# Fills between two convolutions in place of a bias, split value products, and moved weight splits in an audio tower

## The chip, the cores and the metric

The kernel runs on one core of one Trainium2 chip. The metric is the device time of one execution in microseconds (us). Five engines work beside each other and wait for one another through semaphores: TensorE (PE, its weight loads PEld), VectorE (DVE), ScalarE (ACT), GpSimd (POOL) and SyncE (SP), which issues most DMAs.

## The reference

64 clips of 750 samples go through five convolutions with exact GELU, rotary embedding and an RMS norm, then one transformer layer: attention with 32 heads of 32 over the 5 frames of a clip, and a mixture of 8 experts with the best 2 of each token. What matters here, cut:

```python
h = _gelu(_conv1d(x, w1, b1, stride=8, pad=7))       # 1 -> 32 channels
h = _gelu(_conv1d(h, w2, b2, stride=4, pad=3))       # 32 -> 64
h = _gelu(_conv1d(h, w3, b3, stride=5, pad=4))       # 64 -> 256, 5 frames
h = _gelu(_conv1d(h, w4, b4, stride=1, pad=1, groups=GROUPS))
h = _gelu(_conv1d(h, w5, b5, stride=1, pad=0))       # 256 -> 256
...                                                  # rotary, then RMS norm
qkv = _layernorm(h) @ w_qkv                          # 256 -> 3 * 1024
attn = softmax((q @ k.T) * scale); out = (attn @ v) @ w_out + b_out
h = h + (out - mu) / sqrt(var + EPS) * ln_gamma + ln_beta
h = h + ffn(_layernorm(h))                           # 8 experts, squared ReLU, top 2
```

## The kernel before, in words

Tokens stand in three "stacks" of 128 slots (320 real tokens, six clips to a group of 30, four groups to a stack). Every engine has its own instruction list, written out by hand; order within an engine is the order in the code, and semaphores order the engines among each other.

**Convolutions** (TensorE lines 458 to 523). `keep_warm(n, bank)` issues n products of zeros, 512 columns wide, whose result nobody reads: fills. `WARM` gives four counts: before conv1, between conv1 and conv2, before the first turn, behind it. Conv1 is 8 products on 23 rows each, four beside each other; ScalarE writes its GELU in four parts (lines 795 to 806). `bias(2)` writes the bias of conv5's third stack into its bank, one row deep; conv2 follows in four groups (3, 3, 4 and 2 frames), each behind its part of conv1's GELU; conv3 waits for all four GELUs of conv2. float32 products count as two records in the profile.

**xT and the projections** (lines 525 to 563, 624 to 643). Weights and activations of the projections are split into a high and a low part of a reduced float32 type, and a product is three: high by high, high by low, low by high (`product`). For each stack, VectorE computes rotary, moments and the normalized `xn` (lines 1152 to 1167), with roots from GpSimd; TensorE turns `xn` (`turn`); ScalarE copies the turned bank to `xT_hi`; VectorE writes `xT_lo`, the rest. `split_ready(n)` waits for both parts of n stacks. The order behind the first turn is `before_units`: value products of stack 0 first half, turn of stack 1, value second half, value of stack 1, turn of stack 2, value of stack 1, the four q and k products of the first head pair (`qk(0)`), value of stack 2. The projections use three banks in turn: the stack 2 value product takes the bank of the first k product, and `copied` makes it wait for that product's copies, two quadrants by ScalarE (line 866), two by VectorE (line 1179, `k_copy`).

**Weight splits.** The qkv weights come in six pieces of 512 columns. VectorE rounds each (`round_qkv`, line 1096) and takes the rest (`rest_qkv`, line 1101), both 128 x 1024. Pieces 0 to 3 in this order serve the value products and the first half of q and k; pieces 4 and 5 serve the head pairs from the third on. All are done ahead of rotary but the rest of piece 5, which stands between xT_lo of stack 1 and xn of stack 2. GpSimd waits for all six rests (line 1001) before it zeroes the pads of the attention's result; ahead of that it does the roots (lines 963 to 983), two mask copies and the copy of `sel_s` (lines 994 to 999).

Of the kernel before, what the change touches and what calls it, by code (L numbers as in the profile page):

```python
# [26 lines left out]
P = 128  # L27
# [3 lines left out]
KC = DIM // P  # L31
# [31 lines left out]
BANK = 512  # L63
# [22 lines left out]
AHEAD = 2  # L86


WARM = (6, 1, 11, 3)
TAIL_WARM = (2, 1, 5, 2)  # L90
RAW_SLOTS, SPLIT_SLOTS = 4, 3
ECOLS = KC * HIDDEN + HK * DIM
# [14 lines left out]
def unit_of(u):  # L107

    p, s = ORDER[u]
    return s, p, min(Q4, GROUPS - Q4 * s)  # L110


def build(nc, xw, small, w2, w3, w45, rows, consts, w_qkv, w_out, W1, W2, out):
    with ExitStack() as ctx:
        def sb(name, shape, dt=F32, life=ctx):
            return life.enter_context(nc.sbuf_tensor(name, shape, dt))

        def sem(name):
            return ctx.enter_context(nc.semaphore(name))
# [22 lines left out]
        with ExitStack() as early:  # L142
            qkv_hi = sb("qkv_hi", [P, KC, 3 * INNER], F32R, life=early)
            qkv_lo = sb("qkv_lo", [P, KC, 3 * INNER], F32R, life=early)
# [41 lines left out]
        xT_hi = sb("xT_hi", [P, KC, SLOTS], F32R)  # L186
        xT_lo = sb("xT_lo", [P, KC, SLOTS], F32R)
# [23 lines left out]
        ps = ctx.enter_context(nc.psum_tensor("ps", [P, 8, BANK], F32))  # L211
# [4 lines left out]
        ld_small, ld_b5, ld_w2, ld_w45 = sem("ld_small"), sem("ld_b5"), sem("ld_w2"), sem("ld_w45")  # L216
# [6 lines left out]
        const_ready, prob_zero = sem("const_ready"), sem("prob_zero")  # L223
# [15 lines left out]
        xn_ready, xT_mm, xT_high, xT_low = sem("xn_ready"), sem("xT_mm"), sem("xT_high"), sem("xT_low")  # L239
# [62 lines left out]
        def piece_of(it):  # L302
            if it[0] == "v":
                return 4 + it[2]
            return (0 if it[0] == "q" else 2) + it[1] // 4
# [72 lines left out]
        def product(pe, dst, pairs, start=True, stop=True):  # L378

            for i, ((w_hi, w_lo), (x_hi, x_lo)) in enumerate(pairs):  # L380
                pe.matmul(dst, w_hi, x_hi, start=(start and i == 0), stop=False)  # L381
                pe.matmul(dst, w_hi, x_lo, start=False, stop=False)  # L382
                last = pe.matmul(dst, w_lo, x_hi, start=False, stop=(stop and i == len(pairs) - 1))  # L383
            return last

        def att_copy(dst, u):

            s, p, quads = unit_of(u)
            d = dst[:, 2 * p:2 * p + 2, P * s:P * (s + 1)].rearrange("p c (q i) -> p q c i", q=Q4)
            a = ps[:, PV_BANK:PV_BANK + Q4, 0:SCOLS].rearrange("p q (c t) -> p q c t", t=GT)  # L390
            return d[:, 0:quads, :, 0:GT], a[:, 0:quads]
# [60 lines left out]
        def _(pe):  # L452
            def keep_warm(n, bank, columns=BANK):

                for _ in range(n):
                    pe.matmul(ps[:, bank, 0:columns], zeros[:, 0:P], zeros[:, 0:columns], start=True, stop=True)  # L456

            pe.wait_ge(zeros_ready, 1)
            keep_warm(WARM[0], 7)

            for i in range(PAIR):
                pe.wait_ge(ld_x[i], 16)
                first = C2 + SET * CLIPS * i
                for r in range(SETS):
                    x_rows = slice(32 * r, 32 * r + WINDOW)
                    n = CLIPS * min(SET, BLOCKS - SET * r)
                    mm = pe.matmul(ps[C2 * i:C2 * (i + 1), r, 0:n], xw_s[x_rows, 0:C2], xw_s[x_rows, first:first + n],
                                   start=True, stop=True)
                    if i == PAIR - 1:
                        mm.then_inc(conv1_mm, 1)  # L470
            def bias(s):

                pe.matmul(ps[:, CONV5_BANK[s], 0:DIM], ones_s[:], b5_s[:], start=True, stop=False)

            pe.wait_ge(const_ready, 1)
            pe.wait_ge(ld_b5, 16)
            bias(2)
            keep_warm(WARM[1], 6)

            pe.wait_ge(ld_w2, 16)  # L480
            h1_blocks = h1[:].rearrange("p (w b) -> p w b", b=CLIPS)
            for c, (q0, q1) in enumerate(C2_PAIRS):
# [3 lines left out]
                for b in range(2):  # L486
                    for odd in range(PARITIES):
                        at = 2 * q0 + odd + b
                        mm = pe.matmul(ps[C2 * odd:C2 * (odd + 1), CONV2_BANK[c], 0:CLIPS * (q1 - q0)], w2_s[:, b, :],  # L489
                                       h1_blocks[:, at:at + 2 * (q1 - q0) - 1:2, :], start=(b == 0), stop=(b == 1))  # L490
                mm.then_inc(conv2_mm, 1)

            pe.wait_ge(pad_zero, 2)
            pe.wait_ge(conv2_act, SETS)
            for m in range(KC):
                pe.wait_ge(ld_w3[m], 16)
                dst = ps[:, 2 + m, 0:FRAMES * CLIPS].rearrange("p (t b) -> p t b", b=CLIPS)
                for odd in range(PARITIES):
                    for j in range(PAIRS):
# [3 lines left out]
                        mm = pe.matmul(dst[:, odd::2, :], w3_s[rows_, m, odd, j, :],  # L503
                                       h2[rows_, first:first + S3 * (frames - 1) + 1:S3, :],
                                       start=(j == 0), stop=(j == PAIRS - 1))
# [3 lines left out]
            for m in range(KC):  # L509
                pe.wait_ge(conv3_act, m + 1)  # L510
                for j in range(3):
                    mm = pe.matmul(ps[:, 4 + m, 0:FRAMES * CLIPS], w4_s[:, m, j, :], h3[:, m, j:j + FRAMES, :],  # L512
                                   start=(j == 0), stop=(j == 2))
# [5 lines left out]
            for s in range(STACKS):  # L519
                for k in range(KC):  # L520
                    mm = pe.matmul(ps[:, CONV5_BANK[s], 0:DIM], h4[:, k, P * s:P * (s + 1)], w5_s[:, k, :],
                                   start=False, stop=(k == KC - 1))
# [9 lines left out]
            def split_ready(n):  # L532
                pe.wait_ge(xT_high, n)
                pe.wait_ge(xT_low, n)
# [7 lines left out]
            def project(some):  # L542
                for it in some:
                    i = item_at[it]
                    piece = piece_order.index(piece_of(it)) + 1
                    pe.wait_ge(qkv_high, piece)
                    pe.wait_ge(qkv_low, piece)
                    bank = proj_bank(i)
                    same = [j for j in range(i) if proj_bank(j) == bank]
                    if same:  # L550
                        copied(same[-1])
                    if it[0] == "v":
                        _, s, half = it
                        at = 2 * INNER + half * BANK
                        mm = product(pe, ps[:, bank, :],
                                     [((xT_hi[:, k, P * s:P * (s + 1)], xT_lo[:, k, P * s:P * (s + 1)]),
                                       (qkv_hi[:, k, at:at + BANK], qkv_lo[:, k, at:at + BANK])) for k in range(KC)])
                    else:
                        at = (0 if it[0] == "q" else INNER) + it[1] * P
                        mm = product(pe, ps[:, bank, 0:TOK],  # L560
                                     [((qkv_hi[:, k, at:at + P], qkv_lo[:, k, at:at + P]),
                                       (moving(xT_hi, k), moving(xT_lo, k))) for k in range(KC)])
                    mm.then_inc(proj_mm, 1)
# [60 lines left out]
            pe.wait_ge(ld_consts, 16)  # L624
            keep_warm(WARM[2], 6)
            turn(0, 0, 0)
            keep_warm(WARM[3], 6)
            split_ready(1)

            def fill(steps):  # L630
                for what, arg in steps:
                    if what == "turn 1":
                        turn(0, arg, arg)
                    elif what == "out":
                        out_project(arg)
                    else:
                        if arg[0][0] == "v":
                            split_ready(arg[0][1] + 1)
                        else:
                            split_ready(STACKS)  # L640
                        project(arg)

# [419 lines left out]
        def _(dve):  # L1062
# [29 lines left out]
            def round_qkv(n):  # L1092

                a = slice(BANK * piece_order[n], BANK * (piece_order[n] + 1))
                dve.wait_ge(ld_qkv[piece_order[n]], 16)
                dve.tensor_copy(qkv_hi[:, :, a], qkv_raw[:, :, a]).then_inc(qkv_high, 1)

            def rest_qkv(n):
                a = slice(BANK * piece_order[n], BANK * (piece_order[n] + 1))
                dve.wait_ge(qkv_high, n + 1)  # L1100
                dve.tensor_tensor(qkv_lo[:, :, a], qkv_raw[:, :, a], qkv_hi[:, :, a].bitcast(F32), ALU.subtract)\
                   .then_inc(qkv_low, 1)
# [9 lines left out]
            for part, at in ((cos_n, 0), (sin_n, 16)):  # L1112
                dve.tensor_tensor(part.rearrange("p (h d) -> p h d", d=16), table[:, None, at:at + 16].broadcast_to([P, 16, 16]),
                                  rows_s[:, ROW_NORM, :].rearrange("p (h d) -> p h d", d=16), ALU.mult).then_inc(table_n, 1)
            for n in (2, 3, 4):
                round_qkv(n)
                rest_qkv(n)
            round_qkv(5)

            def rope_products(s):  # L1120
                dve.wait_ge(conv5_act, s + 1)
# [25 lines left out]
            def turned(n, s, bank):  # L1147
                dve.wait_ge(xT_high, STACKS * n + s + 1)
                dve.tensor_tensor(turned_to(xT_lo, n, s), turned_ps(n, s, bank), turned_to(xT_hi, n, s).bitcast(F32),
                                  ALU.subtract).then_inc(xT_low, 1)  # L1150
# [11 lines left out]
            rope_sum(2)  # L1162
            moments(1, 2, ropa, rope_y, 3)
            turned(0, 1, 1)
            rest_qkv(5)
            normalize(1, 2)
            turned(0, 2, 2)

            def k_copy(steps):

# [217 lines left out]
            for i in (0, 2):  # L1388
                n = min(P, REAL - P * i)
# [83 lines left out]
```

## Time and profile before

| | us |
|---|---|
| median of 3 runs | 163.79 (162.19 to 164.05) |
| the profiled execution | 163.44 |
| its span, first to last instruction | 161.6 |
| TensorE busy / weight loads / VectorE / ScalarE / GpSimd | 151.9 / 126.7 / 102.4 / 89.2 / 72.9 |

Busy times are those of the span, and engines overlap; a busy TensorE is not one at its peak, because products are pipelined and a record overlaps the next. The chain that ended last is the better guide: followed back from the last instruction, at each step to what released it. "issue" in it is time in which the engine waited for nothing that the profile shows. The mean granted TensorE clock over the span is 0.985 of the full one.

### The profile page before, as it was taken

How to read it: one execution, taken by the hardware profiler on the slowest of the kernel's cores; microseconds unless marked ns; L12 is line 12 of the kernel's file. 1: busy time of each engine (PE TensorE's matmuls, PEld its weight loads, DVE VectorE, ACT ScalarE, POOL GpSimd, SP SyncE). 2: the span in 40 equal slices, each digit the busy share in tenths (PEclk: the TensorE clock that was granted, in tenths of full speed). 3: DMA queues.
4: the chain of work that ended last, by engine and by line, in shares of the span. 5: the costliest groups of instructions: out<-in, count | busy, mean ns of one | idle time of the engine just before them, and what ended most of it. 6: DMA issues, size and time to landing. Idle time of an engine off the chain costs nothing.

```text
span 161.6 us, 4446 instructions
## 1 busy us (share of the span) xinstructions
PE 151.9 (94%) x1706; PEld 126.7 (78%) x1706; DVE 102.4 (63%) x258; ACT 89.2 (55%) x210; POOL 72.9 (45%) x99
## 2 busy tenths in 40 slices
PE   7989999899999999999977899999999999999991
PEld 2368765579677878877755599999879999999990
DVE  2967968753656774766799656278776657475501
ACT  3557149346766672756751134777679778293411
POOL 8800003486399611226986328720197791533000
PEclk9999999999999999999999987999999999999998
DMA  6998912996000061000008001870026000000002
GB/s 165 330 396 281 383 39 77 370 368 225 6 2 4 4 230 33 4 4 4 4 0 261 4 0 8 277 239 0 2 33 230 0 2 4 0 0 0 4 0 81
DMA packets 10902, 16.47 MB, mean 102 GB/s; under 512 B 705, under 2 KB 6658, under 8 KB 10882
## 3 DMA queue, kind: packets, MB, share of 16 engines
q1 hardware_dynamic: 10592, 16.00, 29.6%
q8 instruction: 14, 0.23, 0.6%
q10 hardware_dynamic: 290, 0.18, 0.4%
q14 instruction: 6, 0.05, 0.1%
HBM read 15.86 MB, written 0.33 MB: 100 GB/s over the span
## 4 chain that ended last, share of the span: by engine, by line
PE 69%; DVE 10%; ACT 8%; POOL 7%; issue 4%; DVEq 0%; ACTq 0%
PE ps L381 11%; PE ps L383 10%; PE ps L382 10%; PE ps L720 4%; PE ps L718 4%; PE ps L717 4%; PE ps L503 4%; PE ps L600 3%; PE ps L581 3%; ACT hid_hi L932 3%; PE ps L489 2%; PE ps L456 2%; PE ps L512 2%; POOL exp_lo L1024 2%; ACT relu L933 1%
## 5 line engine op out<-in xcount | busy, mean ns | idle before, releaser
L1024 POOL TENSOR_TENSOR exp_lo<-raw,exp_hi 128x512 fp32r<-128x512 f32 x26 | 33.8, 1324 | 22.4 <-ACT exp_hi L893 21.6
L932 ACT ACTIVATE hid_hi<-relu 128x320 fp32r<-128x320 f32 x32 | 14.9, 465 | 13.7 <-DVE relu L1354 10.5
L381 PE MATMUL ps<-xT_hi,exp_hi 128*128 128x320 f32 (+2 forms) x66 | 21.5, 326 | 0.2
L382 PE MATMUL ps<-xT_lo,exp_hi 128*128 128x320 f32 (+2 forms) x66 | 20.9, 317 | 0.0
L383 PE MATMUL ps<-xT_hi,exp_lo 128*128 128x320 f32 (+2 forms) x66 | 20.9, 316 | 0.0
L717 PE MATMUL ps<-hid_hi,exp_hi 128*128 128x320 f32 x64 | 20.0, 312 | 0.2
L720 PE MATMUL ps<-hid_hi,exp_lo 128*128 128x320 f32 x64 | 19.8, 309 | 0.0
L718 PE MATMUL ps<-hid_lo,exp_hi 128*128 128x320 f32 x64 | 19.8, 309 | 0.0
L893 ACT ACTIVATE exp_hi<-raw 128x512 fp32r<-128x512 f32 x32 | 19.0, 619 | 0.0
L1363 DVE TENSOR_TENSOR hid_lo<-ps,hid_hi 128x320 fp32r<-128x320 f32 x24 | 11.8, 492 | 7.8 <-ACT ps L933 7.6
L1016 POOL TENSOR_TENSOR prob<-prob,ssum 128x240 f32<-128x240 f32 x12 | 8.1, 677 | 16.2 <-DVE ssum L1212 16.2
L381 PEld LDWEIGHTS ps<-xT_hi,exp_hi 128*128 128x128 f32 x66 | 13.0, 197 | 1.0 <-DVE hid_lo L1363 1.0
L382 PEld LDWEIGHTS ps<-xT_lo,exp_hi 128*128 128x128 f32 x66 | 13.1, 198 | 0.0
L383 PEld LDWEIGHTS ps<-xT_hi,exp_lo 128*128 128x128 f32 x66 | 13.0, 197 | 0.0
L1354 DVE SCALAR_TENSOR_TENSOR relu<-ps,share 128x320 f32<-128x320 f32 x24 | 11.4, 485 | 2.4 <-PE ps L383 2.3
L717 PEld LDWEIGHTS ps<-hid_hi,exp_hi 128*128 128x128 f32 x64 | 12.0, 188 | 0.7 <-issue 0.4
L718 PEld LDWEIGHTS ps<-hid_lo,exp_hi 128*128 128x128 f32 x64 | 12.0, 188 | 0.0
L720 PEld LDWEIGHTS ps<-hid_hi,exp_lo 128*128 128x128 f32 x64 | 12.0, 188 | 0.0
L1193 DVE TENSOR_REDUCE smax<-ps 128x8 f32<-128x240 f32 x12 | 4.9, 408 | 10.8 <-PE ps L581 10.8
L381 PE MATMUL ps<-xT_hi,qkv_hi 128*128 128x330 f32 x32 | 11.2, 351 | 0.0
L866 ACT ACTIVATE kbd<-ps 32x330 f32<-32x330 f32 x22 | 9.7, 440 | 2.1 <-PE ps L383 1.9
L456 PE MATMUL ps<-zeros 128*128 128x512 bf16 x31 | 9.5, 435 | 1.2 <-DVE zeros L1063 1.2
(176 smaller groups left out, 359.2 us busy)
## 6 DMA issues: line engine op xcount, KB each, us to landing
raw<-in_W SPq DMA_DIRECT2D x16, 512.0 KB, 7.0
qkv_raw<-in_w_qkv SPq DMA_DIRECT2D x6, 512.0 KB, 11.3
w_s<-in_w SPq DMA_DIRECT2D x3, 640.0 KB, 6.3
raw<-in_w_out SPq DMA_DIRECT2D x1, 1024.0 KB
rows_s<-in_rows SPq DMA_DIRECT2D x1, 384.0 KB, 12.4
xw_s<-in_xw SPq DMA_DIRECT2D x1, 256.0 KB, 2.7
xw_s<-in_xw SPq DMA_DIRECT2D x1, 224.0 KB, 3.0
consts_s<-in_consts SPq DMA_DIRECT2D x1, 170.0 KB, 12.4
```

The source lines that it names most:

```text
L381: pe.matmul(dst, w_hi, x_hi, start=(start and i == 0), stop=False)
L382: pe.matmul(dst, w_hi, x_lo, start=False, stop=False)
L383: last = pe.matmul(dst, w_lo, x_hi, start=False, stop=(stop and i == len(pairs) - 1))
L456: pe.matmul(ps[:, bank, 0:columns], zeros[:, 0:P], zeros[:, 0:columns], start=True, stop=True)
L717: pe.matmul(dst, w_hi, x_hi, start=False, stop=False)
L718: pe.matmul(dst, w_hi, x_lo, start=False, stop=False)
L720: mm = pe.matmul(dst, w_lo, x_hi, start=False, stop=last)
L893: act.activation(dst[:, a], raw[:, j % RAW_SLOTS, a], ACT.Copy).then_inc(raw_high, 1)
L932: act.activation(hid_hi[:, n % (2 * HK), :], relu[:, n % (2 * HK), :], ACT.Square).then_inc(hid_high, 1)
L1024: pool.tensor_tensor(exp_lo[:, slot, a], raw[:, j % RAW_SLOTS, a], exp_hi[:, slot, a].bitcast(F32), ALU.subtract).then_inc(raw_low_pool, 1)
L1354: dve.scalar_tensor_tensor(out=relu[:, n % (2 * HK), :], in0=up_at(n), scalar=0.0, in1=share[:, e % 2, :], op0=ALU.max, op1=ALU.mult).then ...
L1363: dve.tensor_tensor(hid_lo[:, n % (2 * HK), :], square_at(n), hid_hi[:, n % (2 * HK), :].bitcast(F32), ALU.subtract).then_inc(hid_low, 1)
```

## The change

`WARM` goes from (6, 1, 11, 3) to (6, 5, 9, 2). `bias(2)` with its two waits moves from between conv1 and conv2 to behind conv2. A value product no longer waits for both parts of its xT at once: it waits for the high part, issues the products of the high part with both parts of the weight, then waits for the low part and issues the rest. On VectorE the rest of piece 4 and the rounding of piece 5 move from ahead of rotary, and the rest of piece 5 from between the second xT and the third xn, all three to behind the third xT_lo.

```diff
-WARM = (6, 1, 11, 3)
+WARM = (6, 5, 9, 2)
...
+        def product_high(pe, dst, pairs):
+
+            for i, ((w_hi, w_lo), (x_hi, x_lo)) in enumerate(pairs):
+                pe.matmul(dst, w_hi, x_hi, start=(i == 0), stop=False)
+                pe.matmul(dst, w_hi, x_lo, start=False, stop=False)
+
+        def product_rest(pe, dst, pairs):
+
+            for i, ((w_hi, w_lo), (x_hi, x_lo)) in enumerate(pairs):
+                last = pe.matmul(dst, w_lo, x_hi, start=False, stop=(i == len(pairs) - 1))
+            return last
...
-            pe.wait_ge(const_ready, 1)
-            pe.wait_ge(ld_b5, 16)
-            bias(2)
             keep_warm(WARM[1], 6)
...
                 mm.then_inc(conv2_mm, 1)
 
+            pe.wait_ge(const_ready, 1)
+            pe.wait_ge(ld_b5, 16)
+            bias(2)
             pe.wait_ge(pad_zero, 2)
             pe.wait_ge(conv2_act, SETS)
...
-                        mm = product(pe, ps[:, bank, :],
-                                     [((xT_hi[:, k, P * s:P * (s + 1)], xT_lo[:, k, P * s:P * (s + 1)]),
-                                       (qkv_hi[:, k, at:at + BANK], qkv_lo[:, k, at:at + BANK])) for k in range(KC)])
+                        pairs = [((xT_hi[:, k, P * s:P * (s + 1)], xT_lo[:, k, P * s:P * (s + 1)]),
+                                  (qkv_hi[:, k, at:at + BANK], qkv_lo[:, k, at:at + BANK])) for k in range(KC)]
+                        pe.wait_ge(xT_high, s + 1)
+                        product_high(pe, ps[:, bank, :], pairs)
+                        pe.wait_ge(xT_low, s + 1)
+                        mm = product_rest(pe, ps[:, bank, :], pairs)
...
             keep_warm(WARM[3], 6)
-            split_ready(1)
...
-                        if arg[0][0] == "v":
-                            split_ready(arg[0][1] + 1)
-                        else:
+                        if arg[0][0] != "v":
                             split_ready(STACKS)
...
-            for n in (2, 3, 4):
+            for n in (2, 3):
                 round_qkv(n)
                 rest_qkv(n)
-            round_qkv(5)
+            round_qkv(4)
...
-            rest_qkv(5)
             normalize(1, 2)
             turned(0, 2, 2)
+            rest_qkv(4)
+            round_qkv(5)
+            rest_qkv(5)
```

## Rows read from the trace of the kernel before

**Rows 1.** Page, chain that ended last, share by engine.

```profile
PE 69%; DVE 10%; ACT 8%; POOL 7%; issue 4%; DVEq 0%; ACTq 0%
```

**Rows 2.** Chain in order of time, 0 to 13 us: start us, us, what.

```profile
1.17 2.74 PE ps L456 x6
...
5.92 1.15 PE ps L473 x2
7.07 0.54 PE ps L456
7.61 3.94 PE ps L489 x32
11.54 0.52 issue
```

**Rows 3.** Timeline of TensorE: start us, us, engine, line, operation, tiles, count, idle before.

```profile
7.91 0.85 PE L489 MATMUL ps<-h,w_s 128*64 128x192 f32 x4
...
9.83 0.63 PE L489 MATMUL ps<-h,w_s 128*64 128x192 f32 x4
...
21.73 1.13 PE L473 MATMUL ps<-b_s,ones_s 1*128 1x256 f32 x4
...
25.48 2.54 PE L456 MATMUL ps<-zeros 128*128 128x512 bf16 x11
...
28.24 0.81 PE L456 MATMUL ps<-zeros 128*128 128x512 bf16 x3
```

**Rows 4.** Chain in order of time, 26 to 42 us.

```profile
27.50 0.41 DVE xn L1144
...
29.29 0.35 issue
...
35.97 0.24 PE ps L381
...
39.89 0.23 PE ps L381
...
41.79 0.50 ACT h L843
```

**Rows 5.** Timeline of ScalarE, conv1's last GELU and the first xT.

```profile
8.04 0.40 ACT L806 ACTIVATE h<-ps,small_s 128x192 f32<-128x192 f32 x1
...
28.44 0.38 ACT L847 ACTIVATE xT_hi<-ps 128x256 fp32r<-128x256 f32 x1 [0.32 <-PE ps L529]
```

**Rows 6.** Timeline of VectorE, 20 to 42 us.

```profile
21.98 0.69 DVE L1096 CAST qkv_hi<-qkv_raw 128x1024 fp32r<-128x1024 f32 x1
24.37 0.43 DVE L1124 TENSOR_TENSOR ropa<-x,hb 128x256 f32<-128x256 f32 x1 [1.70 <-ACT x L834]
...
30.07 0.41 DVE L1144 TENSOR_SCALAR xn<-ropa,mv,rstd 128x256 f32<-128x256 f32 x1
...
32.54 1.22 DVE L1101 TENSOR_TENSOR qkv_lo<-qkv_raw,qkv_hi 128x1024 fp32r<-128x1024 f32 x1
33.67 0.41 DVE L1144 TENSOR_SCALAR xn<-ropa,mv,rstd 128x256 f32<-128x256 f32 x1
35.29 0.42 DVE L1149 TENSOR_TENSOR xT_lo<-ps,xT_hi 128x256 fp32r<-128x256 f32 x1 [1.21 <-ACT xT_hi L847]
38.00 1.02 DVE L1179 COPY kbd<-ps 32x330 f32<-32x330 f32 x2 [2.29 <-PE ps L383]
```

**Rows 7.** Timeline of GpSimd, 30 to 42 us.

```profile
36.17 0.39 POOL L995 CAST maskk_s<-consts_s 128x240 bf16<-128x240 f32 x1
...
36.86 1.04 POOL L999 CAST sel_s<-consts_s 128x1024 fp32r<-128x1024 f32 x1
```

**Rows 8.** Instructions of lines 966 and 1231: ns min/median/max, first and last start.

```profile
L966 POOL TENSOR_TENSOR rstd<-var,power x9: 550/551/1404, 32.8 to 91.1; 128x1 f32<-128x1 f32 x9
...
L1231 DVE TENSOR_TENSOR exp_lo<-raw,exp_hi x6: 639/662/1772, 71.8 to 104.1; 128x512 fp32r<-128x512 f32 x6
```

**Rows 9.** Windows: us, busy by engine (count), granted clock, DMA share, GB/s.

```profile
95.40:98.70 3.30, 3.30 (x14) 3.30 (x13) 2.90 (x16) 0.95 (x3) 2.00 (x2) 0.50 0.00 0
```

## The prediction

> **What bounds the kernel now.** The first view is the chain that ended last: TensorE holds 69% of it, VectorE 10%, ScalarE 8%, GpSimd 7% [rows 1]. So a change pays where TensorE gets shorter work, or where it stands still. This one edits only the first 40 us, and there I read the chain piece by piece [rows 2]: up to 12 us it is all TensorE, with six fills, conv1, the bias row of conv5's third stack, one fill, conv2, then 0.52 us of waiting for the last GELU before conv3.
>
> The second thing to see is the clock. The granted clock of a window reads 1.00 here too, but the instructions tell the level: six 512-column fills take 2.74 us at the start, 11 of them 2.54 us at 25 us [rows 2, 3], so a fill costs about 0.43 us in the first place (the last one's tail left out) and 0.22 in the second: 1.2 and 2.4 GHz. It is still the low level at 7.9 us, where four conv2 records need 0.85 us, and it changes about when the four of 9.83 us run (0.63 us) [rows 3]. Everything before about 10 us runs at half speed.
>
> The third view is the chain from 27 to 42 us, xT and the projections [rows 4]. The lower part of the first xT is there at 29.29 us, 0.35 us later TensorE begins the first value product, and from there to 41.3 us it hardly stands still. That stretch ends in the value product of stack 2 (from 39.89 us, six steps of 0.23), behind whose copy ScalarE scales h at 41.79 us and the attention starts; so its end moves everything that follows.
>
> **Part 1, fills for the bias.** Out of the gap between the convolutions go the bias, 1.15 us, and one fill, 0.54 us [rows 2]; in come five fills at 0.43 us, 2.13 us. At the low clock conv2 starts 0.44 us later. If the clock rises at the same moment, 0.44 us of low-clock work is left over for the high clock, where it takes 0.22 us: conv2 ends at 11.76 us instead of 11.54. The bias now follows conv2. Four such records took 1.13 us at the high clock [rows 3], so its two take 0.55 us; they lie in the 0.52 us in which TensorE waited for the GELU [rows 2]. Cost 0 to 0.1 us; without that cover it would be the 0.55. Its two waits (the ones row, the load of b5) were met at 5.92 us already and hold nothing. Sum of part 1: **+0.2 us**; bounds -2.5 (first rival) and +0.5 (the clock rises only after conv2).
>
> **Part 2, fewer fills around the first turn.** Of 11 fills from 25.48 us two go. The 11 end about when xn does, 27.91 us [rows 3, 4], so nine leave TensorE idle for 0.43 us in front of the same wait: zero. The third fill behind the turn must go for part 3 to pay: three from 28.24 us hold TensorE to about 28.9, two to 28.67 [rows 3].
>
> **Part 3, higher products first.** xT_hi of stack 0 is there at 28.82 us, xT_lo at 29.29 [rows 5, 4]. The value product now waits for the first only. With the same 0.36 us behind the wait it starts at 29.18 instead of 29.64; its four higher products take 0.92 us, and by then the lower part is there. The work is the same six products in another order; the second wait per item (six items) stands behind queued products and costs nothing. The next turn needs the second xn, written by VectorE until 30.48 us [rows 6], and TensorE gets there at 30.56. So the whole 0.46 us arrives.
>
> **Part 4, the moved splits.** Before, pieces 4 and 5 were rounded and piece 4's rest was taken by 22.67 us, and VectorE then stood idle 1.70 us until x5 came [rows 6]: moving those two away frees nothing. Piece 5's rest is another matter: 1.22 us at 32.54, right in front of the third xn, which starts at 33.67 us [rows 6]. Without it that xn starts near 32.5, when its root is there, and the third turn is ready before TensorE wants it. With part 3 the third xT_lo is done at about 35.16 us instead of 35.71 [rows 6], and the first q product, at 35.97 in the chain [rows 4], comes about **0.55 us earlier**.
>
> Now what is queued behind the splits on VectorE. After that xT_lo come 1.22 + 0.69 + 1.22 us; with the overlap of neighbours about 3.0 us, from 35.1 to 38.1. Behind them wait the two quadrant copies of the first k, 1.02 us, at 38.00 us before, with VectorE idle for 2.29 us ahead of them [rows 6]. They could start at 37.45 now but start at 38.1 and end at 39.1. They empty the bank of the stack 2 value product. TensorE, which could begin that at 39.34, waits for them and begins about 0.5 us behind their end (0.35 for the wait, as at 29.29, and the chain's count), at 39.6: **0.25 us of the 0.55 is given back** even so. GpSimd's zeroing of the att pads waits for the last split too, but is wanted only behind the attention's first unit; pieces 4 and 5 are used from its fourth unit on.
>
> And the splits can be disturbed. GpSimd has two mask copies (0.4 us at most) and the 1.04 us copy of sel in that very stretch [rows 7]. A root that it does in 0.55 us took 1.40 us when piece 5's rest ran on VectorE, and a split of 0.64 us on VectorE took 1.77 us in one case beside a GpSimd split [rows 8]. So the two exclude each other, and a mask copy that gets in between adds its length to VectorE's row: one makes the 0.3 us that is left zero, both make it 0.3 us late. Bounds of parts 3 and 4 together: -0.55 (no cover lost) and +1.2 (second rival). I take **0.0**, one mask copy, the middle of the three cases with rows.
>
> The Trainium skill ("SBUF — State Buffer", section "SBUF: two separate sides") calls what the two engines share an exclusive lock, held for a whole instruction by whichever starts first; the two long instructions agree. By that rule with GpSimd first each time, the result would be the second rival.
>
> **Sum.** The profiled execution took 163.44 us, its span 161.6 and 1.8 around it; it lies 0.35 below the median of the three runs, 163.79, and inside their 162.19 to 164.05. 163.44 + 0.2 + 0.0 = **163.6 us**: no change.
>
> **Rivals.**
>
> *The fills raise the clock earlier.* If five fills do for the clock what a bias row and one fill did not, it rises before conv2. Conv2's twelve frames took 3.94 us [rows 2], 2.4 of them low: 0.45 us a frame low, 0.22 high, 2.7 us in all. Fills half at the high clock end near 7.3 and conv2 near 10.0; at the earliest it ends at 9.0, bound by conv1's last GELU, done at 8.44 us [rows 5], with two frames behind it. Against 11.54 that is -1.5 to -2.5; I take -1.7, nearer the first: 161.7 us. For it: the low level lasted through conv1 and the bias although TensorE hardly stood idle. Against it: the fills change only what ran for a microsecond ahead of the stretch that did raise the clock. The Trainium skill ("TensorE: Matmul & The Clock Gate", section "What's actually happening") says that activity releases a throttle, at a moment that differs between runs. The rows agree that it rose under sustained work; by that rule part of the runs would come out as in this rival.
>
> *VectorE's row decides (slower).* GpSimd's sel copy gets in before the last split, beside both mask copies. The splits then end near 39.6 us, the k copies at 40.6, and TensorE starts the stack 2 value product at 41.1 against 39.89: 163.44 + 0.2 + 1.2 = 164.8 us. It decides from the point where the k copies end later than about 39.4. For it: the roots are no longer held up for 0.85 us (1.40 less 0.55), so the mask and sel copies come earlier and meet the splits. Against it: GpSimd must win three times.
>
> *The clock falls for want of fills.* 0.65 us less filling stands around the first turn. At 95.4 us the granted clock was 0.50 for 3.3 us [rows 9], which loses up to 1.65 us; such a fall near 30 us gives 163.6 + 1.65 = 165.3 us. Against it: the gap that opens is 0.43 us, and part 3 closes the next. If the fall at 95.4 is missing in other runs, it takes 1.65 us off either kernel and says nothing of the change.
>
> **Chances.** Forecast 0.60 (its own range 162.9 to 164.2), clock earlier 0.20, VectorE's row 0.14, clock falls 0.04, other 0.02. Eight in ten lie from 161.7 to 164.8 us, from the first rival to the second. 2% is 3.3 us, about what a measurement of this kernel can tell from no change; no case reaches it alone. Faster 0.03 (an earlier clock and no fall at 95 us together), within 0.95, slower 0.02.
>
> **What will show it.** Conv2 starting near 8.0 us and the bias ending as conv3 begins (part 1); four records of conv2's first group at 0.85 us, or well under it (first rival); the first value product at 29.2 us plus part 1's shift (part 3); no split between the second xT_lo and the third xn, the first k's VectorE copies directly behind the last split, TensorE idle in front of the stack 2 value product (part 4). If that product comes over 0.5 us earlier, measured from conv2's end, part 4 is wrong; if the first q product does not come 0.55 us earlier, part 3 is.

## The result, and the profile after

Over 20 runs of each, the changed kernel takes 162.90 us (159.81 to 164.06) and the kernel before 163.61 (161.88 to 166.64). The ratio is **0.9856 [0.9818, 0.9895]**, 1.4% faster where I had forecast no change. It compares only the executions of each kernel within 1.5% of its fastest, 9 of 21 of the changed kernel and 13 of 20 of the one before; over all runs the means are 162.24 and 163.80, 1.0% apart, and the medians 0.4%. The profiled execution took 163.45 us, against 163.44 before.

So the two profiled executions are equal, and the difference lies in executions that no first profile showed. I first read what I had predicted from. The page's chain by engine, answering to [rows 1]:

```profile
PE 68%; DVE 10%; ACT 8%; POOL 7%; issue 4%; DVEq 0%; ACTq 0%
```

The chain from 0 to 48 us (start us, us, what), answering to [rows 2, 4]; L468 are fills, L479 conv1, L498 conv2, L485 the bias, L389 a value product:

```profile
1.17 2.74 PE ps L468 x6
3.91 2.21 PE ps L479 x7
6.13 2.25 PE ps L468 x5
8.38 3.27 PE ps L498 x32
11.65 0.62 PE ps L485 x2
12.27 0.85 PE ps L515 x4
...
27.67 0.42 DVE xn L1156
...
29.00 0.13 issue
29.14 0.47 PE ps L389
...
39.71 0.47 PE ps L389
...
41.86 1.31 ACT h L855 x3
```

Conv2 ends at 11.65 us (11.54 before), the bias behind it ends as conv3 begins, the first value product starts at 29.14 instead of 29.64, and ScalarE scales h, where the attention starts, at 41.86 against 41.79. VectorE from 32 to 41 us (start, us, engine, line, operation, tiles, idle before), answering to [rows 6]:

```profile
32.60 0.41 DVE L1156 TENSOR_SCALAR xn<-ropa,mv,rstd 128x256 f32<-128x256 f32 x1 [0.47 <-POOL rstd L995]
34.83 0.42 DVE L1161 TENSOR_TENSOR xT_lo<-ps,xT_hi 128x256 fp32r<-128x256 f32 x1 [1.81 <-ACT xT_hi L859]
35.17 1.22 DVE L1113 TENSOR_TENSOR qkv_lo<-qkv_raw,qkv_hi 128x1024 fp32r<-128x1024 f32 x1
36.30 0.78 DVE L1108 CAST qkv_hi<-qkv_raw 128x1024 fp32r<-128x1024 f32 x1
37.12 1.28 DVE L1113 TENSOR_TENSOR qkv_lo<-qkv_raw,qkv_hi 128x1024 fp32r<-128x1024 f32 x1
38.43 2.07 DVE L1193 COPY kbd<-ps 32x330 f32<-32x330 f32 x4
```

The third xn starts 1.07 us earlier, the three splits fill the gap ahead of the k copies, and the copies follow the last split without a pause. GpSimd in the same stretch, answering to [rows 7]:

```profile
35.25 1.29 POOL L1006 CAST maskq_s<-consts_s 128x128 bf16<-128x128 f32 x1
36.48 0.85 POOL L1007 CAST maskk_s<-consts_s 128x240 bf16<-128x240 f32 x1
...
37.64 1.66 POOL L1011 CAST sel_s<-consts_s 128x1024 fp32r<-128x1024 f32 x1
```

The half-clock spell of [rows 9] is there as well, 0.6 us earlier (window us, busy by engine, granted clock, DMA share, GB/s):

```profile
91.90:94.70 2.80, 2.23 (x20) 2.08 (x19) 1.19 (x5) 0.32 (x1) 0.00 (x0) 1.00 0.00 0
94.80:98.10 3.30, 3.30 (x15) 3.30 (x14) 2.60 (x19) 1.20 (x4) 1.33 (x2) 0.50 0.00 0
98.20:100.10 1.90, 1.90 (x15) 1.90 (x14) 1.65 (x1) 0.88 (x2) 1.90 (x2) 1.00 0.05 9
```

### The profile page after: what moved, and what is told of

Its sections match the earlier page's. It is cut to its first block, busy times and chain, and to the rows that moved or that the text cites. A ratio compares the mean times of both kernels' runs of the same rounds, so it can differ in the third digit from the quotient of the medians.

```text
span 161.7 us, 4439 instructions
## 1 busy us (share of the span) xinstructions
PE 152.1 (94%) x1704; PEld 126.4 (78%) x1707; DVE 102.4 (63%) x258; ACT 89.2 (55%) x210; POOL 74.2 (46%) x99
## 4 chain that ended last, share of the span: by engine, by line
PE 68%; DVE 10%; ACT 8%; POOL 7%; issue 4%; DVEq 0%; ACTq 0%
PE ps L381 9%; PE ps L382 8%; PE ps L383 8%; PE ps L732 4%; PE ps L729 4%; PE ps L730 4%; PE ps L515 4%; PE ps L615 4%; PE ps L468 3%; PE ps L596 3%; ACT hid_hi L944 3%; PE ps L498 2%; PE ps L524 2%; PE ps L389 2%; POOL exp_lo L1036 2%
## 5 line engine op out<-in xcount | busy, mean ns | idle before, releaser
L381 PE MATMUL ps<-xT_hi,exp_hi 128*128 128x320 f32 (+2 forms) x66 | 21.4, 324 | 0.2
L381 PEld LDWEIGHTS ps<-xT_hi,exp_hi 128*128 128x128 f32 x66 | 13.0, 198 | 1.0 <-DVE hid_lo L1377 1.0
L381 PE MATMUL ps<-xT_hi,qkv_hi 128*128 128x330 f32 x32 | 11.2, 351 | 0.0
L468 PE MATMUL ps<-zeros 128*128 128x512 bf16 x29 | 9.8, 474 | 1.3 <-DVE zeros L1075 1.2
```

## The experiments

Seventeen runs, of which the traces turned out to matter as much as the times: each shows when the clock rose (conv2's duration tells it), when the attention starts, and whether there is a spell at half clock.

| kernel (trace) | conv2 us | ACT scales h at us | span us | spell at half clock |
|---|---|---|---|---|
| before / after | 4.01 / 3.34 | 41.79 / 41.86 | 161.6 / 161.7 | 3.4 us at 95 / the same |
| e1 / e3 | 3.63 / 3.54 | 42.08 / 41.91 | 162.3 / 161.9 | 3.4 at 95 / the same |
| e2 / e4 | 2.82 / 2.82 | 39.39 / 40.22 | 157.8 / 158.8 | none / none |
| e5 / e6 | 2.82 / 2.82 | 41.19 / 40.56 | 161.5 / 162.2 | 3.4 at 95 / 6.8 at 93 |
| e7 / e8 | 3.38 / 2.82 | 41.68 / 38.82 | 160.0 / 157.2 | none / none |
| e9 / e10 | 4.14 / 2.82 | 41.94 / 40.56 | 160.3 / 162.2 | none / 6.8 at 74 |
| e11 / e12 | 5.39 / 2.82 | 43.15 / 38.80 | 161.5 / 157.2 | none / none |
| e13 / e14 | 2.82 / 4.13 | 40.58 / 41.34 | 158.9 / 159.7 | none / none |
| e15 / e16 | 5.35 / 2.82 | 43.06 / 40.05 | 164.8 / 158.4 | 6.8 at 95 / none |
| e17 | 2.82 | 39.94 | 160.4 | 3.4 at 94 |

Without a spell the span is the start of the attention plus 118.4 us within about 0.2. In e15 and e17 1.1 us of added fills come on top. Conv2's time in the table is by its records, up to 0.07 us more than in the chain. The runs were taken on five chips (e1 to e4; e5 to e8; e9 to e12; e13 to e15; e16 and e17). On these the kernel before had means of 163.19 to 163.93 us and lowest times of 160.49 to 161.99, so lowest times from different chips are a weak comparison.

**e1, the fills alone** (part 1 without the rest).

```diff
-WARM = (6, 1, 11, 3)
+WARM = (6, 5, 11, 3)
...
-            bias(2)          # with its two waits, ahead of conv2
+            bias(2)          # with its two waits, behind conv2
```

> Part 1 alone: five fills between conv1 and conv2, the bias behind conv2; fills of 11 and 3 around the first turn, value products and splits as before. Clock theory (the fills bring TensorE's full clock on earlier in part of the runs): fast runs 1.5 to 2.3 us below before, ratio 0.986 to 0.991. Work theory (the gain is in xT and the projections): 0.2 us above before, ratio 1.001.

164.11 us, 1.0115 [1.0065, 1.0165]: a little slower, where the theory of an earlier clock wanted it faster. That theory falls as the cause of the gain. The ratio, 1.9 us, is too large as the price of part 1: it rests on 11 of 30 executions of before, those near its lowest of 160.54, and on 10 of 12 of e1. The means, 163.99 against 163.75, differ by 0.24 us, about the 0.2 of part 1's sum, and e10 below finds 0.1 between the lowest times.

**e2, the rest alone** (parts 2 to 4; the bias and one fill ahead of conv2 as before).

```diff
-WARM = (6, 5, 9, 2)
+WARM = (6, 1, 9, 2)
```

> Parts 2 to 4 alone: the bias and one fill stay between conv1 and conv2; fewer fills around the first turn, split value products and moved splits as after. Clock theory: within 0.3 us of before, ratio 0.998 to 1.001. Work theory: 1.5 to 2.3 us below before, ratio 0.986 to 0.991.

162.22 us, 0.982 [0.9759, 0.988], mean 162.38 against 163.75 of before. The gain is in parts 2 to 4. The trace shows an execution of another kind; its chain to 10 us, with L501 conv2, and VectorE at the last early split and rotary:

```profile
5.32 0.62 PE ps L485 x2
5.94 0.32 PE ps L468
6.26 0.15 issue
6.41 2.82 PE ps L501 x32
```

```profile
20.67 0.69 DVE L1108 CAST qkv_hi<-qkv_raw 128x1024 fp32r<-128x1024 f32 x1
22.04 0.43 DVE L1136 TENSOR_TENSOR ropa<-x,hb 128x256 f32<-128x256 f32 x1 [0.69 <-ACT x L846]
```

Here the full clock is up before the bias (two records 0.62 us, 1.15 in [rows 2]), conv2 takes 2.82 us instead of 3.94 and ends at 9.23, and rotary follows x at once, 2.3 us earlier than in [rows 6].

**e3, the changed kernel again**, no edit, for another trace.

> The changed kernel once more, for another execution's trace and more times. Clock theory: its runs fall into groups some 2 to 3 us apart, and in an execution of the fast group the four records of conv2's first group take well under 0.85 us. Work theory: conv2's first group as slow as in the first trace, and the gain behind 27 us.

162.54 us, 0.9874 [0.9796, 0.9952]. Its trace is again one with conv2 at 3.54 us, so it tells nothing of the early clock.

**e4, one split moved** (after, with the rest of piece 4 and the rounding of piece 5 ahead of rotary again).

```diff
-            for n in (2, 3):
+            for n in (2, 3, 4):
...
-            round_qkv(4)
+            round_qkv(5)
...
-            rest_qkv(4)
-            round_qkv(5)
```

> The changed kernel with only the rest of piece 5 moved behind the third xT_lo; the rest of piece 4 and the rounding of piece 5 stay ahead of rotary. Both theories: the first k's copies no longer stand behind the splits, so the stack 2 value product starts 0.4 to 0.55 us earlier behind conv2's end, and fast runs come 0.3 to 0.5 us below after, ratio to before 0.982 to 0.984 if after is at 0.986.

161.80 us, 0.9906 [0.9861, 0.9952], mean 161.62. The best are 160.19 to 160.78, 0.4 to 0.9 behind the best of after, not below it as expected: with the early clock these two splits do hold rotary (x is there at 22.71 us, rotary starts at 23.39). That they are free was my step; it holds only when the clock rises later. The mean is 0.6 us below after's all the same; 9 of 12 executions had no spell.

**e5, the kernel before again**, no edit, for a trace with the early clock.

> The kernel before once more, for another execution's trace. Early-clock theory (in part of the executions TensorE's full clock comes during conv1, the convolutions end some 2.3 us earlier, and VectorE's splits of pieces 4 and 5 then hold up rotary): if the clock rises before conv2 here, the first rotary product starts directly behind the rounding of piece 5, near 23.4 us, with VectorE idle for less than 0.2 us ahead of it, 1.3 us later than the 22.04 of the kernel with parts 2 to 4. Products theory (the split value products carry the gain): VectorE idle there for about 0.7 us or more, as in that kernel.

163.57 us, 1.0035 [0.9981, 1.009]. The trace is the wanted one. VectorE at the same place as in [rows 6]:

```profile
23.11 0.69 DVE L1096 CAST qkv_hi<-qkv_raw 128x1024 fp32r<-128x1024 f32 x1
23.71 0.42 DVE L1124 TENSOR_TENSOR ropa<-x,hb 128x256 f32<-128x256 f32 x1
```

The 1.70 us of idle time are gone: rotary waits for the rounding of piece 5.

**e6, the splits alone** (before, with part 4).

```diff
-            for n in (2, 3, 4):
+            for n in (2, 3):
...
-            round_qkv(5)
+            round_qkv(4)
...
-            rest_qkv(5)
             normalize(1, 2)
             turned(0, 2, 2)
+            rest_qkv(4)
+            round_qkv(5)
+            rest_qkv(5)
```

> The kernel before with only the three splits moved behind the third xT_lo; bias, fills and value products as before. Early-clock theory: in mean 0.7 to 1.4 us below before, the fastest executions near 160.0 us. Products theory: within 0.3 us of before.

162.92 us, 1.0027 [0.9982, 1.0071], mean 163.62: no gain, a miss for the theory that the splits alone carry it.

**e7, more fills in the tail** (after, to take the spell near 95 us away).

```diff
-TAIL_WARM = (2, 1, 5, 2)
+TAIL_WARM = (2, 3, 5, 4)
```

> The changed kernel with four more fills (two and two) in the idle stretches of TensorE between attention and the experts. If the fall to half clock near 95 us is what parts executions near 160 from those near 163.5 us, executions with a mean granted clock of 0.99 or less become rarer than the 20 of 27 of the changed kernel, and the median falls by 1 to 2 us below it; if the two groups come from the rise of the clock alone, the share and the median stay within 0.5 us.

159.70 us (159.50 to 161.84), 0.9874 [0.9815, 0.9934], mean 160.09; the mean granted clock was at least 0.998 in all six. The stretch in which after had its spell (columns as above):

```profile
94.00:97.50 3.50, 3.50 (x27) 3.50 (x27) 2.57 (x20) 1.64 (x5) 0.94 (x2) 1.00 0.00 0
```

With four more fills, about 0.9 us, the clock stayed up. The mean fell by 2.15 us against the changed kernel's 162.24.

**e8, the last split between the k copies** (after).

```diff
-            rest_qkv(5)
...
-            k_copy(before_units)
+            k_copy([("project", [("k", 0)])])
+            rest_qkv(5)
+            k_copy([("project", [("k", 1)])])
```

> The changed kernel with the rest of piece 5 between the VectorE copies of the first and the second k in place of ahead of both. Both theories: the first k's copies start 0.9 to 1.3 us earlier, the stack 2 value product follows the second k product without a wait, 0.5 us earlier than in the changed kernel from conv2's end, and the median comes 0.4 to 0.8 us below the changed kernel's 162.5 to 162.9.

161.97 us (158.96 to 163.11), 0.9806 [0.9735, 0.9878]. Its attention starts at 38.82 us, the earliest but one of all the traces: what part 4 gives back at the stack 2 value product can be kept.

**e9 to e12, four kernels with the tail fills of e7**, to compare work without the spell: before; before with part 1; parts 2 to 4 alone; and e8's order. Each is the earlier kernel with e7's edit:

```diff
-TAIL_WARM = (2, 1, 5, 2)
+TAIL_WARM = (2, 3, 5, 4)
```

> The kernel before with the four fills between attention and experts and nothing else. Fall theory (most of what was measured between before and after is how often and how long the clock falls near 95 us): no falls, so executions near 160.5 (clock up during conv1) and 162.2 (clock up during conv2), median 161 to 162.2, 1.3 to 2.5 us below before; the changed kernel with these fills, at 159.7, is then 1 to 2 us better by work alone. Work theory (before is slower for its work, the falls are beside the point): within 0.7 us of before.

> Part 1 with the four tail fills. If part 1 costs what the sum said, each group lies 0.1 to 0.3 us above that of before with tail fills; if it brings the clock forward in executions in which it would rise during conv2, that group lies 1 us or more lower, or is rarer.

> Parts 2 to 4 with the four tail fills. Early-clock theory: the group with the clock up during conv1 at 159.5 to 159.7, 1.0 us below before with tail fills; the other group 0 to 0.3 us below. If the sum's zero for parts 3 and 4 held everywhere: both groups as before with tail fills.

> The changed kernel with the rest of piece 5 between the copies of the first two k, and the four tail fills: the version that these runs point to. 0.5 us below the changed kernel with tail fills: fast group 158.9 to 159.1, the other near 161.3, median near 159.2, 4 us below before.

| with tail fills | median us | lowest | ratio to before without them |
|---|---|---|---|
| e9, before | 162.23 | 160.31 | 0.9886 [0.9833, 0.9938] |
| e10, part 1 | 162.06 | 160.40 | 0.9918 [0.9868, 0.9968] |
| e11, parts 2 to 4 | 160.07 | 159.54 | 0.9802 [0.9742, 0.9862] |
| e12, e8's order | **159.10** | 158.98 | 0.9754 [0.9698, 0.9811] |

Part 1 costs 0.1 us between the lowest of e9 and e10, parts 2 to 4 save 0.77 between e9 and e11; the means of these four, 162.18, 162.00, 160.40 and 159.50 us, put the saving at 1.8. e12 beats both kernels, the changed one by 3.8 us in the median, of which 3.2 come with the fills (e7) and 0.6 are left for the order. VectorE in it:

```profile
35.01 1.02 DVE L1192 COPY kbd<-ps 32x330 f32<-32x330 f32 x2 [0.46 <-PE ps L383]
36.06 1.23 DVE L1113 TENSOR_TENSOR qkv_lo<-qkv_raw,qkv_hi 128x1024 fp32r<-128x1024 f32 x1
37.32 1.02 DVE L1192 COPY kbd<-ps 32x330 f32<-32x330 f32 x2
```

The first two copies, which free the bank, now wait for TensorE's k product and not for a split. e11's own trace shows a third moment for the clock (L485 bias, L501 conv2):

```profile
5.97 1.15 PE ps L485 x2
7.12 0.54 PE ps L468
7.66 5.32 PE ps L501 x32
```

All of conv2 ran at the low level, and the execution took 163.39 us, the slowest of its seven.

**e13, e14 and e16, the halves of the gain alone**, with tail fills: e13 is e6 with them; e14, run again as e16, is before with parts 2 and 3.

```diff
-WARM = (6, 1, 11, 3)
+WARM = (6, 1, 9, 2)
...
-                        mm = product(pe, ps[:, bank, :], ...)
+                        pe.wait_ge(xT_high, s + 1)
+                        product_high(pe, ps[:, bank, :], pairs)
+                        pe.wait_ge(xT_low, s + 1)
+                        mm = product_rest(pe, ps[:, bank, :], pairs)
```

> The three splits moved, nothing else, with the four tail fills. Splits theory (rotary no longer waits for VectorE when the clock comes early): fastest group 159.5 to 159.8, 0.6 to 0.9 us below before with tail fills (160.3 to 160.4). Pair theory (without the split value products the time is given back at the k copies): fastest group at 160.1 to 160.4.

> Split value products and the fewer fills around the first turn, splits as before, with the four tail fills. Splits theory: fastest group within 0.2 us of before with tail fills. Products theory: 0.5 to 0.9 us below it. Pair theory: 0.2 to 0.4 us below it.

> Split value products and fewer fills around the first turn, with the tail fills, once more, for executions with an early clock. Pair theory: those near 160.0 to 160.3 (before with tail fills 160.3 to 160.4), because VectorE's splits still hold rotary. Products theory: at 159.5 to 159.8, as with parts 2 to 4 together.

e13: 162.40 us, lowest 160.55, 0.993 [0.9831, 1.0028]. e14: 162.20, lowest 161.48, 1.0011 [0.9947, 1.0076]. e16: 161.54, lowest 160.27, 0.9909 [0.9853, 0.9965]. Against e9's lowest 160.31, the splits alone give -0.24 us (slower) and the products alone 0.04; both together (e11) 0.77. These are single lowest executions from several comparisons, and single traces scatter more: the attention of the kernel before starts at 41.19 us in e5, that of e16 at 40.05. The medians of e13 and e14 lie within 0.2 us of e9's 162.23 too, but that of e16 is 0.7 below it, so that the products alone give nothing is not firm. The traces show each half stopped at the other's wait. e13, VectorE and then TensorE at the stack 2 value product (L381):

```profile
34.42 1.53 DVE L1096 CAST qkv_hi<-qkv_raw 128x1024 fp32r<-128x1024 f32 x1
35.99 1.22 DVE L1101 TENSOR_TENSOR qkv_lo<-qkv_raw,qkv_hi 128x1024 fp32r<-128x1024 f32 x1
37.25 2.07 DVE L1181 COPY kbd<-ps 32x330 f32<-32x330 f32 x4
```

```profile
38.42 0.47 PE L381 MATMUL ps<-qkv_hi,xT_hi 128*128 128x512 f32 x1 [0.87 <-DVE kbd L1181]
```

The rounding took 1.53 us instead of 0.69 and TensorE stood 0.87 us for the copies. e16, VectorE at rotary, with the early clock:

```profile
22.62 0.69 DVE L1108 CAST qkv_hi<-qkv_raw 128x1024 fp32r<-128x1024 f32 x1
23.22 0.42 DVE L1136 TENSOR_TENSOR ropa<-x,hb 128x256 f32<-128x256 f32 x1
```

There rotary is held by the splits again, and the product's gain starts from a late xn.

**e15 and e17, five fills ahead of the attention** (e2 and after), to see whether shifting the tail against the clock decides the spell.

```diff
+            keep_warm(5, 3)      # behind fill(before_units)
```

> Parts 2 to 4 with five fills, 1.1 us, between the stack 2 value product and the attention, no tail fills. Alignment theory (the spell near 95 us depends on when attention ends against the clock): executions with a granted clock of 1.000 fall from 6 of 12 to 0 to 2 of 12, and the mean rises by 1.1 us plus 0.7 to 1.5. Rival (the share hangs on something else in parts 2 to 4): half stay at 1.000 and the mean rises by 1.1.

> The changed kernel with five fills, 1.1 us, between the stack 2 value product and the attention, no tail fills. Alignment theory: the mean rises by 1.8 to 2.6 us over the changed kernel's 162.15, and no more than one execution in ten keeps a granted clock of 1.000 (7 of 27 in the changed kernel). Rival: the mean rises by 1.1 us and a quarter keep it.

e15: 164.12 us, 0.9956 [0.9812, 1.01], mean 163.63. e17: 162.18, 0.9943 [0.9883, 1.0002], mean 163.21. Executions without any spell fell from 6 of 12 (e2) to 1 of 6, and from 7 of 27 (after and e3) to none of 6. The means rose by 1.25 and 0.97 us, of which 1.1 are the fills, less than the 1.8 to 2.6 expected. So the shares speak for the shift and the means don't: not settled.

## Why the prediction was wrong

**What held.** In an execution like the one predicted from, nearly every step did. Conv2 starts at 8.38 us, 0.3 later than the 8.05 that the terms gave, and ends at 11.65 (11.76 predicted); the bias costs about 0.1 us (conv3 starts 0.62 us behind conv2's end, 0.52 before); the first value product starts at 29.14 (29.18, and part 1's shift). The first q product comes 0.47 us earlier (35.35 in TensorE's timeline, against 35.82 there before; predicted 0.55). The k copies sit directly behind the last split, at 38.43 (38.1), and the stack 2 value product is at 39.71 against 39.72 before in the timeline: gain and give-back cancel, the 0.0 that I took. GpSimd's mask copy of [rows 7] was stretched from 0.39 to 0.85 us, the copy of sel from 1.04 to 1.66. The Trainium skill ("SBUF — State Buffer", section "SBUF: two separate sides") calls that an exclusive lock; e13's 1.53 us rounding, beside a 1.71 us copy of sel, agrees.

**What failed, first step: "moving those two away frees nothing".** It rested on VectorE's 1.70 us of idle time in front of rotary [rows 6], in one execution. Where the clock rises by the end of conv1, the convolutions end about 2 us earlier and that slack is gone. This early clock is in 10 of the 19 traces. Of the eight traces with these two splits ahead of rotary, the four in which the clock rose during conv2 have 1.1 to 1.7 us of idle time there (before, e1, e9, e14) and the four with the early clock none (e4, e5, e10, e16); in those, rotary starts 0.5 to 1.0 us behind x.

The earlier x is not all of it. VectorE's splits wait for the loads of the weights, and these landed earliest of all 19 traces in the one that I predicted from. The first rounding and the first x, in before and then in e5:

```profile
10.23 0.69 DVE L1096 CAST qkv_hi<-qkv_raw 128x1024 fp32r<-128x1024 f32 x1 [1.28 <-DMA qkv_raw<-in_w_qkv]
23.95 0.38 ACT L834 ACTIVATE x<-ps 128x256 f32<-128x256 f32 x1 [1.44 <-PE ps L521]
```

```profile
11.87 0.69 DVE L1096 CAST qkv_hi<-qkv_raw 128x1024 fp32r<-128x1024 f32 x1 [2.93 <-DMA qkv_raw<-in_w_qkv]
22.29 0.39 ACT L834 ACTIVATE x<-ps 128x256 f32<-128x256 f32 x1 [1.44 <-PE ps L521]
```

In the other 17 traces that rounding started between 10.80 and 12.01 us. From before to e5 x came 1.65 us earlier and the last rounding ended 1.1 us later; together they turn 1.70 us of idle time into 1.0 us of delay. No run takes the two apart.

By the lowest times, part 3 alone and part 4 alone then give next to nothing (e16, e13): one leaves the splits ahead of rotary, the other still waits for both parts of xT and for the k copies; together they give 0.77 us, the difference of the lowest times of e9 and e11. Where conv2 takes 3.3 to 4.1 us, the sum of zero stands: 41.86, 41.91 and 41.68 us for the attention's start in the changed kernel (after, e3, e7), 41.79 and 41.94 before (before, e9). Products alone start it at 41.34 (e14), so part 4 gives the 0.5 us back, as predicted.

**Second step: the spell at 95 us "says nothing of the change".** The mean granted clock was 1.000 in 6 of the 100 comparison executions of before, and in 7 of 27 of the changed kernel. A spell costs 1.0 to 3.2 us (span less the attention's start less 118.4, in e17 also less its fills: e17 1.0, before 1.4, e5 1.9, e6 3.2). The seven of the changed kernel without one took 159.81 to 160.64 us, whereas nearly all of before's carry one.

How the gain divides between work and spell is not shown. The mean granted clock is 0.982 in the 100 and 0.988 in the 27; an estimate from that difference, 0.65% of the span, gives the spells at most 1.0 of the 1.56 us between the two means. But with the tail's fills the executions without a spell do not come closer together: their means are 162.07 us for before (11 of e9's 12) and 160.09 for the changed kernel (all six of e7). There 5 of e7's six lie at 160.25 or less and only 4 of e9's twelve below 161.5, so the samples seem to differ in how often the clock came early, too; one execution of each was traced.

The fills make the spell rare: 53 of 61 executions with them have a mean clock of 0.995 or more, and 11 of 12 in e9 against none of 23 of the kernel before on the same chip. They do not exclude it: 4 of 6 in e14 and 2 of 6 in e16 stay at 0.984 to 0.989, and e10's trace has a spell at 74 us. Why the change makes it rarer is not shown; that the tail begins at another moment is the guess that e15 and e17 leave open.

**The rivals.** The first, that the fills raise the clock earlier, is not borne out: with fills in place conv2 took 2.82 us in 5 of 9 traces (e4, e8, e10, e12, e17), with the bias in 5 of 10 (e2, e5, e6, e13, e16). An earlier clock there was, and it came with either. The Trainium skill ("TensorE: Matmul & The Clock Gate", section "What's actually happening") has the moment differ between runs; the traces agree, with 2.82, 3.3 to 4.1 and 5.4 us of conv2, and this was the sentence to have made the sum by: two sums, one for each moment. Conv2 stayed at the low level to its end in two traces, both with the bias (e11, e15), too few to say. The second rival did not decide: in after the first pair of k copies ends at 39.47 us, just at the point where it was to begin (39.4), and not at its own 40.6. The third did not happen.

## What to carry to other kernels

Idle time in one profile is slack of that execution. Where an early phase can run at two clock levels, every wait behind it has two versions, and loads land at different times, too; so profile a few times and make the sum once for each. Two edits can each show next to nothing and together be worth something, when each stops at the wait that the other removes; take them apart one at a time and also put them together before dropping either.

## What the runs showed of the hardware

The clock rose at three places in the same program: by the end of conv1 (bias records at the full level at 5.32 us, e2), during conv2, or behind it (e11, about 13 us). With the same parts 2 to 4 the first x is there at 22.01 us (e2) or 25.76 (e11), and the attention starts at 39.39 or 43.15, the same 3.75 us apart.

VectorE's first rounding of the weights, which waits for their load, started between 10.23 (before) and 12.01 us (e17) over the 19 traces.

In the tail the clock fell to 0.50 for 3.4 or 6.8 us although TensorE had been busy for 2.23 of the 2.80 us before it (after), and four more 512-column fills, 0.9 us, kept it up in all six executions of e7, though not in all of e14's and e16's. Those fills cost less than the spell: the kernel before gained 1.1% from them alone (e9).
